# Attention output turned on TensorE, query and weight casts on ScalarE, four and four row buffers, six setup buffers, wide routing operations

## What was changed

Setup: `wide` has six buffers in place of two, each with a semaphore of its own; all eight weight splits stand inside the key and value steps; the turned input is stored in halves.

Attention: TensorE turns the split output into a score slot, and ScalarE copies it out, in place of a DMA; ScalarE makes the queries' and weights' high parts and scales the weights' scales, in place of GpSimd; the exponent waits for all maxima of its piece before the first segment; `probs` has four buffers in place of three and `rows` four in place of five.

Projections and routing: the value projections stand between the query and key projections, and ScalarE evicts them without their bias, which is added to the turned context in the stream; the running sums go by groups of four tiles; the sixteen rounds of comparison, product and sum become one of each, in bfloat16.

```diff
-        wide = sb("wide", [P, 2, KT, CH])
+        wide = sb("wide", [P, NW, KT, CH])        # NW = 6
...
-                if n >= 2:
-                    sp.wait_ge(s["wide_free"], n - 1)
+                if n >= NW:
+                    sp.wait_ge(s["wide_free"], n - NW + 1)
...
                 elif e[0] == "k":
+                    if n < 3:
+                        wide_high(2 + 2 * n)
                     keys(n)
                 else:
                     values(n)
                     if n < 3:
-                        wide_high(2 + n)
-            for n in range(5, 8):
-                wide_high(n)
+                        wide_high(3 + 2 * n)
...
-        NS, NP, NR, NPT = 3, 3, 5, 6
+        NS, NP, NR, NPT = 3, 4, 4, 6
...
+        def split(k):
+            return [k - LAG - 1] if 0 <= k - LAG - 1 <= LAST else []
...
-        for u in range(len(UNITS)):
-            USES += [("piece", 2 * u), ("piece", 2 * u + 1)]
-            if u in ASK:
-                USES.append(("ask", ASK[u]))
+        for k in range(STEPS):
+            if k <= LAST:
+                USES += [("piece", 2 * k), ("piece", 2 * k + 1)]
+                if k in ASK:
+                    USES.append(("ask", ASK[k]))
+            USES += [("turn", u) for u in split(k)]
...
-                sp.dma_start_transpose(oT[:, u % 3, 0:w], orow[:, u % 2, 0:w * DH]).then_inc(s[f"ot_in{u % 3}"], 16)
...
-                    own(pool.tensor_tensor(straight, straight, crossed, ALU.add))
-                    own(pool.tensor_copy(high, straight))
+                    pool.tensor_tensor(straight, straight, crossed, ALU.add).then_inc(s["q_summed"], 1)
                 else:
+                    pool.wait_ge(s["q_high"], m + 1)
...
+            def turn_output(u):
+                w = 2 * len(sides(u))
+                n = USE["turn", u]
+                pe.wait_ge(s["o_split"], u + 1)
+                slot_free(pe, n)
+                for i in range(w):
+                    ins = pe.transpose(turned(n)[:, P * i:P * (i + 1)], orow[:, u % 2, DH * i:DH * (i + 1)], ident16[:])
+                ins.then_inc(s["o_turned"], 1)
...
                 for u in weighed(k):
                     weigh(u)
+                for u in split(k):
+                    turn_output(u)
...
+                act.wait_ge(s["negmax_ready"], max(MAXES[u, e] for e, k0, k1, c0 in segments(u, p)))
                 for e, k0, k1, c0 in segments(u, p):
-                    act.wait_ge(s["negmax_ready"], MAXES[u, e])
...
+            def take_turned(u):
+                w = 2 * len(sides(u)) * DH
+                act.wait_ge(s["o_turned"], u + 1)
+                if u >= 3:
+                    act.wait_ge(s["y_step"], u - 2)
+                act.copy(oT[:, u % 3].rearrange("p i n -> p (i n)")[:, 0:w], turned(USE["turn", u])[:, 0:w]).then_inc(s["ot_in"], 1)
+
+            def queries_high(m):
+                w = CH * len(GROUPS[ASKS[m][0]])
+                act.wait_ge(s["q_summed"], m + 1)
+                act.copy(qT[0][:, m % 3, 0:w], qraw[:, 0:w]).then_inc(s["q_high"], 1)
...
             for k in range(STEPS + 1):
+                if k - 4 in ASK:
+                    queries_high(ASK[k - 4])
+                if k - 2 in FIELDS:
+                    weights_high(*FIELDS[k - 2])
+                if k in FIELDS and FIELDS[k][1] == 0:
+                    scale_block(FIELDS[k][0])
                 for g in finished(k - 1):
                     take_tiles(g)
+                for u in split(k - 1):
+                    take_turned(u)
...
+            for n in range(2 * KT * NC):
+                project(n)
+                if n >= 1:
+                    for t in VALUES_AT(n):
+                        values(t)
+                if n == 11:
+                    places()
...
-                if n == 5:
+                for t in VALUES_AT(n):
+                    act.wait_ge(s["v_done"], t + 1)
+                    act.copy(mem.v1[:, t, :, 0:HD], VALUES[t % 2].rearrange("p (h d) -> p h d", d=HD)).then_inc(s["v_free"], 1)
+                if n == 0:
                     act.wait_ge(s["shifted"], 1)
                     act.activation(prob[:], prob[:], ACT.Exp).then_inc(s["exped"], 1)
...
-            own(v.tensor_copy(seen[:, 1, :], mask[:, 0, :]))
-            for t in range(2, NT):
-                own(v.tensor_tensor(seen[:, t, :], seen[:, t - 1, :], mask[:, t - 1, :], ALU.add))
+            own(v.tensor_reduce(fours[:], mask[:].rearrange("p (g a) e -> p g e a", a=TPC), AX.X, ALU.add))
+            own(v.tensor_copy(seen[:, 1, :], fours[:, 0, :]))
+            for g in range(2, NC):
+                own(v.tensor_tensor(seen[:, g, :], seen[:, g - 1, :], fours[:, g - 1, :], ALU.add))
...
+            own(v.tensor_tensor(hit[:], eids, idxf[:].rearrange("p t (k a) -> p t k a", a=1).broadcast_to([P, NT, TOPK, E]),
+                                ALU.is_equal))
...
-            for t in range(NT):
-                own(v.tensor_tensor(hit[:], ..., ALU.is_equal))
-                own(v.tensor_tensor(hit2[:], hit[:], ..., ALU.mult))
-                own(v.tensor_reduce(posk[:, t, :], hit2[:], AX.X, ALU.add))
-                v.wait_ge(s["v_done"], t + 1)
-                v.tensor_tensor(mem.v1[:, t, :, 0:HD], ..., ALU.add).then_inc(s["v_free"], 1)
+            own(v.tensor_scalar(pos[:], LP[:], float(CAP), None, ALU.min))
+            own(v.tensor_tensor(hit[:], hit[:], pos[:].rearrange("p t (a e) -> p t a e", a=1).broadcast_to([P, NT, TOPK, E]), ALU.mult))
+            own(v.tensor_reduce(posk[:], hit[:], AX.X, ALU.add))
...
-                act.copy(cT[:, n % 2], TR[:]).then_inc(s["cT_ready"], 1)
+                for k in range(KT):
+                    half = slice(2 * P * k, 2 * P * (k + 1))
+                    act.activation(cT[:, n % 2, half], TR[:, half], ACT.Identity, bias=bv[:, k:k + 1]).then_inc(s["cT_ready"], 1)
```

More of the change, by code:

```diff
@@ L91, in setup_phase @@
         sem = lambda n: ctx.enter_context(nc.semaphore("s0_" + n))
+        NW = 6
         xn = sb("xn0", [P, NT, D])
@@ L109, in setup_phase @@
         VP = [ps(f"VP{i}", [P, CH]) for i in range(2)]
-        names = ("x_in0 x_in1 const_in rope_in wide_in0 wide_in1 wide_scaled wide_high wide_free x_out pool dve rstd_ready both_ready stat_ready "
+        names = ("x_in0 x_in1 const_in rope_in wide_scaled wide_high wide_free x_out pool dve rstd_ready both_ready stat_ready "
                  "xn_ready xg_ready turned high g_low x_low k_done k_free k_turned k_high v_done v_high v_out")
-        s = {n: sem(n) for n in names.split()}
+        s = {n: sem(n) for n in [f"wide_in{i}" for i in range(NW)] + names.split()}
         block = ctx.enter_context(nc.Block())
@@ L140, in load_wide @@
             def load_wide(n):
-                if n >= 2:
-                    sp.wait_ge(s["wide_free"], n - 1)
+                arrived = s[f"wide_in{n % NW}"]
+                if n >= NW:
+                    sp.wait_ge(s["wide_free"], n - NW + 1)
                 if n < 4:
                     for q in range(4):
-                        sp.dma_start(wide[:, n % 2, :, P * q:P * (q + 1)],
-                                     io["Wq"][4 * n + q].rearrange("(k p) n -> p k n", p=P)).then_inc(s[f"wide_in{n % 2}"], 16)
+                        sp.dma_start(wide[:, n % NW, :, P * q:P * (q + 1)],
+                                     io["Wq"][4 * n + q].rearrange("(k p) n -> p k n", p=P)).then_inc(arrived, 16)
                 else:
                     rows = slice(4 * DH * (n - 4), 4 * DH * (n - 3))
-                    sp.dma_start(wide[:, n % 2].rearrange("p k n -> p (k n)").rearrange("p (h c) -> p h c", h=4),
-                                 io["Wo"][rows, :].rearrange("(h d) c -> d h c", d=DH)).then_inc(s[f"wide_in{n % 2}"], 16)
+                    sp.dma_start(wide[:, n % NW].rearrange("p k n -> p (k n)").rearrange("p (h c) -> p h c", h=4),
+                                 io["Wo"][rows, :].rearrange("(h d) c -> d h c", d=DH)).then_inc(arrived, 16)
             load_wide(0)
@@ L156, in _ @@
             sp.dma_start(sin[:], io["sin"]).then_inc(s["rope_in"], 16)
-            for n in range(2, 6):
+            for n in range(2, 8):
                 load_wide(n)
[L159 to L164, removed]
+            for half in range(2):
+                sp.wait_ge(s["x_low"], NT // 4 * (half + 1))
+                for part in range(2):
+                    now = slice(N // 2 * half, N // 2 * (half + 1))
+                    sp.dma_start(mem.xTd[part][:, :, now], xT[part][:, :, now]).then_inc(s["x_out"], 16)
+            sp.wait_ge(s["x_out"], 4 * 16)
+            sp.sem_inc(s["x_low"], -(NT // 2))
         def wide_parts(n):
-            src = wide[:, n % 2]
+            src = wide[:, n % NW]
             if n < 4:
@@ L276, in _ @@
                     keys_low(n)
-            v.sem_inc(s["v_high"], -NC)
+            for n in ("turned", "high"):
+                v.sem_inc(s[n], -NT)
+            v.sem_inc(s["k_free"], -3 * NC)
```

(126 more changed lines are left out.)

8 lines of the change are left out of this document (2 added, 6 removed).

## The program it belongs to

```python
xn = layernorm(x)
# layer 0, attention: 16 heads of 128 columns, one key and value head, rotary positions, causal
q, k = rotate(heads(xn0 @ Wq)), rotate(xn0 @ Wk)          # xn0 = layernorm(xn) * gamma
s = softmax(causal(q k^T / sqrt(128))) @ (xn0 @ Wv) @ Wo
# layer 0, feed-forward: 4-bit weights with one scale for 32, hidden size 2048
f = (gelu(xn @ Wg^T) * (xn @ Wu^T)) @ Wd^T
x = x + s * silu(f)
xn = layernorm(x)
# layer 1, attention: 16 heads of 16 columns, biases, alibi, causal
s = softmax(causal(q k^T / 4 + alibi)) @ (xn @ Wv + bv) @ Wo + bo
# layer 1, mixture: 64 experts of 96, the 8 best per row, at most 64 rows in each expert
f = moe(xn)
x = x + s * silu(f)
```

## The kernel as it stood

| what | value |
|---|---|
| span: PE, DVE, ACT, POOL busy | 1939.4, 1771.9, 1252.1, 1056.5 |
| 400 to 600: PE, DVE, ACT, POOL busy | 182.42, 194.84, 128.70, 137.13 |
| 600 to 800: PE, DVE, ACT, POOL busy | 182.62, 192.72, 132.66, 131.05 |
| 400 to 800: POOL scales and casts of weights (L568, L572) | 7.0 and 13.2 |
| 1060 to 1120: the subtraction L711 | 20.63 for 17 instructions |
| 1420 to 1560: PE, DVE, ACT, POOL busy | 79.52, 91.18, 35.74, 60.03 |

### Profiler output for the unedited kernel

How to read it: one execution, slowest core, us unless ns; L and a number is a source line. 1 busy time by engine, 2 the same in 40 slices (tenths; PEclk the granted TensorE clock), 3 DMA queues, 4 the chain that set the end, 5 groups by cost and what they waited for, 6 DMA issues and landing times. The chain is left out here.

```text
span 2284.3 us, 43252 instructions
## 1 busy us (share of the span) xinstructions
PE 1939.4 (85%) x17023; PEld 1251.0 (55%) x17023; DVE 1771.9 (78%) x2708; ACT 1252.1 (55%) x1674; POOL 1056.5 (46%) x899
## 2 busy tenths in 40 slices
PE   4499999999998999999689999655888999988786
PEld 3267777777766777777555555332335455543332
DVE  6489999999999999999387776596875655567752
ACT  4577666666666666666234443410454555457575
POOL 2456666676666667664110000527770000028773
PEclk9799999999999999999899999875999999999897
DMA  4399999999999999999850000117207544722321
GB/s 129 103 166 174 170 172 162 171 165 168 165 167 163 169 163 168 167 168 169 170 207 0 0 0 0 64 66 189 67 14 160 137 122 119 159 86 86 90 80 53
DMA packets 750408, 282.69 MB, mean 124 GB/s; under 512 B 683234, under 2 KB 738582, under 8 KB 748554
## 3 DMA queue, kind: packets, MB, share of 16 engines
q1 hardware_dynamic: 737930, 254.89, 56.9%
q0 software_dynamic: 12288, 25.21, 3.8%
HBM read 82.64 MB, written 46.33 MB: 56 GB/s over the span
## 5 line engine op out<-in xcount | busy, mean ns | idle before, releaser
L711 DVE TENSOR_TENSOR a_rows<-a_probs,a_rows 128x1024 f16<-128x1024 f32 x272 | 526.1, 1973 | 6.3 <-ACT a_rows L758 5.7
L1629 DVE TENSOR_REDUCE s_pmax<-s_MX 128x1 f32<-128x512 f32 (+3 forms) x640 | 366.2, 607 | 183.9 <-PE s_MX L1400 90.5
L750 ACT ACTIVATE a_probs<-a_S,a_negmax 128x1024 f32<-128x1024 f32 (+7 forms) x384 | 316.8, 863 | 322.6 <-DVE a_negmax L696 167.7
L1549 ACT ACTIVATE s_PT<-s_ST 128x1024 f32<-128x1024 f32 (+3 forms) x320 | 278.5, 895 | 287.6 <-PE s_ST L1422 177.0
L628 PE MATMUL a_S<-k_part,acc 128*128 128x512 f16 (+3 forms) x1920 | 386.2, 349 | 11.6 <-POOLq L562 6.4
L647 PE MATMUL a_O<-v_part,x 128*128 128x129 f16 x4368 | 276.5, 225 | 41.7 <-DVE a_out L705 30.6
L647 PEld LDWEIGHTS a_O<-v_part,x 128*128 128x128 f16 x4368 | 265.4, 100 | 51.4 <-DVE a_out L705 37.9
L1400 PE MATMUL s_MX<-s_ks,s_qs 102*128 102x512 bf16 (+3 forms) x640 | 226.0, 374 | 74.9 <-DVE s_pmax L1629 52.8
L694 DVE TENSOR_REDUCE a_piecemax<-a_S 128x1 f32<-128x1024 f32 (+7 forms) x256 | 252.7, 987 | 42.2 <-PE a_S L628 31.4
L758 ACT CAST a_rows<-a_probs 128x1024 f16<-128x1024 f32 x272 | 271.9, 1048 | 19.5 <-DMA x<-a_rows 11.4
L628 PEld LDWEIGHTS a_S<-k_part,acc 128*128 128x128 f16 x1920 | 174.0, 98 | 160.8 <-ACT a_probs L750 7.6
(11 more groups left out here) (210 smaller groups left out, 3286.2 us busy)
## 6 DMA issues: line engine op xcount, KB each, us to landing
xe<-zeros SPq DMA_DIRECT2D x8, 1024.0 KB, 17.2
s_rows<-xe SPq DMA_DIRECT2D x32, 256.0 KB, 3.1
ye<-s_res SPq DMA_DIRECT2D x32, 256.0 KB, 2.2
s_qs<-qd SPq DMA_DIRECT2D x96, 64.0 KB
s_wgu<-in_gate SPq DMA_DIRECT2D x32, 192.0 KB, 3.2
s_wgu<-in_up SPq DMA_DIRECT2D x32, 192.0 KB, 3.9
s_wd<-in_down SPq DMA_DIRECT2D x32, 192.0 KB, 4.2
s_ks<-kd SPq DMA_DIRECT2D x18, 256.0 KB
```

What stands on the lines that cost most here:

```text
L711: v.tensor_tensor(rows[:, n % NR, HALF:], probs[:, n % NP, :], rows[:, n % NR, 0:HALF], ALU.subtract).then_inc(s["rows_low"], 1)
L750: ins = act.activation(probs[:, n % NP, here], S[USE["piece", n] % NS][:, here], ACT.Exp, bias=negmax[:, u % 4, e:e + 1])
L1549: act.activation(PT[:, u % 2, 2 * pr:2 * pr + 2, q0:CH], ST[pr][:, :, q0:CH], ACT.Exp).then_inc(s["exp_done"], 1)
L1629: ins = v.tensor_reduce(pmax[:, j % 2, hd, tt, r:r + 1], MX[n % 2][:, 0:w], AX.X, ALU.max)
```

## On the chip

The kernel now needs 3.2% less time.

The changed kernel takes 2213.95 us (median of four runs, 2210.7 to 2216.53) against 2288.06 us: a ratio of 0.9677, with a 95% interval of 0.9659 to 0.9694, 74 us less. The profiled execution took 2213.66 us and has a span of 2211.8 us.

| program | before | after | difference |
|---|---|---|---|
| setup | 81.7 | 76.2 | -5.5 |
| layer 0 attention | 1053.7 | 1008.8 | -44.9 |
| layer 0 feed-forward | 293.8 | 292.5 | -1.3 |
| layer 1 projections and routing | 117.0 | 95.7 | -21.3 |
| layer 1 stream | 738.1 | 738.6 | +0.5 |

What follows compares the result with a forecast made beforehand. Each stage had its own limit: setup a wait before TensorE's first query projection, routing VectorE's chain, attention VectorE, 97% busy and slowed by GpSimd. 2288 - 14 - 28 - 15 = 2231 us, range 2190 to 2264.

Steps and rivals of the forecast that it cites:

- Attention, 15 us forecast: Layer 0 attention, 1,050 us, VectorE 97% busy: less GpSimd work shortens VectorE's subtraction; 15 us of gain counted after costs.
- The gross gain of 40 us: Attention: query casts (24.9 us) and weight work (20.2 us) leave GpSimd, saving 16 us per 400, some 40 over the stage.
- I leave 15 us of the 40: Attention: of some 40 us gained, 15 are kept, against a lost score slot and four more TensorE transposes per unit.
- The lost slot: Attention: the turned output takes one of three score slots in every unit, so scores wait for the previous unit's exponent.
- the fourth probability buffer: Attention: said to end much of ScalarE's 65.4 us wait for the subtraction; no gain of its own was given.
- The four transposes: Attention: TensorE, 91% busy, gets four more transposes per unit, a cost without a size of its own.
- Setup, 14 us forecast: Setup: six buffers and earlier weight splits take 14 us off the 22.6 us wait before TensorE's first query projection.
- Routing, 28 us forecast: Routing ahead of layer 1, a chain on VectorE: shorter sums, evictions moved off VectorE and an earlier exponent give 28 us.
- The running sums: Routing: fourteen running sums on VectorE (13.3 us) become a few steps, about 11 us less.
- the earlier exponent: Routing: the exponent comes five projections earlier; part of the 28 us, without a size of its own.
- The wide operations: Routing: three operations in sixteen rounds (10.9, 11.1, 11.0 us) become three wide ones, some 10 us each; small gain.
- The way to slower: Attention: the lost score slot stalls each of 136 units by 1 us, giving 2382 us; slower had chance 0.07.

## Review

### Why the time came out inside the range, though each of its three terms was off

The main cause of the 74 us is the work taken off GpSimd in layer 0's attention. With setup and routing alone changed the kernel took 2259.88 us and the attention stage 1054.3 us; with the casts and scales moved to ScalarE as well, the stage took 1019.9 us, 34 less; with all of the change 1008.8 us. With the casts put back on GpSimd and all else changed, the stage took 1045.7 us, and with GpSimd repeating casts that nobody reads, 1044.5 us. Setup and routing are the next 26 us (2259.88 against 2285.8 us for the kernel before, timed beside it), and the turn on TensorE together with the exchange of buffers (four and four in place of three and five) another 11.

The prediction was 2231 us, 2190 to 2264, and faster: that was right. Its sum was 57 us of gain (14 in setup, 28 in routing, 15 in attention) where 74 were measured, and each of the three terms was off: attention gave 30 us more, setup and routing 15 us less. That the sum missed by only 17 us is in part luck, since these errors cancel by half.

- **Attention, 15 us forecast, 44.9 measured.** The mechanism was right: VectorE limits the stage, and GpSimd's work stretches its subtraction. The gross gain of 40 us came from the mean, 94 us of lengthening for 268 us of GpSimd work. In fact the casts taken off alone cut the subtraction by 64.6 us over the stage (531.7 to 467.1 us busy), and the stage by 34, since VectorE then idles (in 200 to 1000 us it is busy 755 us in place of 777). TensorE is no full limit there either: it is busy 755 us too, and waits 45 us for slots, VectorE's results, turned rows and ScalarE's copies of the projection's output. So the 40 came near by two errors, too little cut from the subtraction and all of it counted as time. The step that failed is "I leave 15 us of the 40", 25 us taken off for the lost score slot and TensorE's four transposes: with the exchange of buffers the turn gained 11 us instead.
- **The lost slot.** The loss is real but the change pays for it itself. With three probability and five row buffers and everything else as changed, the stage took 1051.4 us: the exponent waits 98.9 us for the subtraction, holds its slot, and TensorE waits 53.0 us for slots. With four and four it waits 4.3. With the output turned by a DMA the same exchange is worth 0.7 us (1019.9 against 1019.2). The prediction set the fourth probability buffer down as a gain of its own, without a number; in these kernels the exchange is the condition on which the turn costs nothing. The two rings were only changed together, so what the fourth probability buffer does by itself stays open.
- **The four transposes.** TensorE took 21.2 us for 220 of them in 400 us, some 0.4 us a unit, and the turn still gained 10 us of stage (1019.2 to 1008.8, buffers four and four in both). The traces show where: with the DMA doing the turn, TensorE waited in 800 us 17.2 us for VectorE's result and 19.1 for turned probability rows, and ScalarE 104.9 for rows to be emptied and 33.0 for the weights' scales to be loaded; with the turn on TensorE these are 0.8, none, 4.1 and 7.2, and the DMA engines' busy share, as the profile counts it, is 0.87 to 0.90 in place of 1.02 to 1.04.
- **Setup, 14 us forecast, 5.5 measured.** The gap in front of the first query projection did go from 22.6 to 11.3 us. But the splits that had stood behind the key and value steps now stand inside them, on ScalarE ahead of copies that TensorE's next step needs, and TensorE's last value step ended at 64.9 us in place of 59.0: it waited 10.2 us for VectorE's copies of the turned input in place of 6.9, and its key matmuls took 10.1 us in place of 7.4. The forecast counted the gap and not the steps. This is read from the traces; no kernel had the splits moved alone.
- **Routing, 28 us forecast, 21.3 measured.** The running sums gave 10.5 us (14.8 to 4.3) and the earlier exponent 10.2 (VectorE's wait 11.74 to 1.52), near the forecast. The wide operations were forecast at 10 us each and took 8.69, 4.96 and 8.69. What was missed is a new wait: TensorE's counts come after twelve projections in its order, and VectorE stands 11.73 us for them. By the trace 4.75 us of it are the attention stage's mechanism the other way round: VectorE's wide comparison, with two SBUF inputs, made a GpSimd subtraction of 1.16 us last 9.28 us, ScalarE waited 5.95 us for that, and TensorE 4.75 us for ScalarE. An estimate for the comparison comes from the Trainium skill, "VectorE: DVE Perf Modes", section "The TRN2 errata — SBUF-src ops pay a fixed extra latency per instruction": its formula for a float32 tensor_tensor add, (N+151)/0.96 ns, gives 8691 ns at N = 8192 and 1224 ns at 1024. The 8.69 us of the comparison and the undisturbed subtraction's 1.2 us agree with it.
- **The way to slower** (1 us of slot stall in each of 136 units, 2382 us) did not come. The kernel that comes nearest to it is the one with three and five buffers and the turn on TensorE: 42.6 us more of stage than the change, 0.3 us a unit.

Left open: whether the counts placed earlier among the projections, or a comparison in shorter pieces, would take the 11.73 us away, and how far the attention stage could still shrink with TensorE 97% busy; neither was tried.

### What to carry to other kernels

Where VectorE is the limit, look at the shortest and the mean time of its widest operation with two SBUF operands: if the timeline shows GpSimd's operations across the long ones, the difference is likely GpSimd's doing, and casts that a free ScalarE can take (here 66% busy) can be worth far more than GpSimd's own path suggests (34 us of stage here). The other way round, before making such a VectorE operation very long (8.69 us here), look at what GpSimd has to do meanwhile and who waits for it. A buffer and the user of a scarce slot belong together: count for every slot what its holder waits for, since an exchange of buffers that is worth nothing in one design (0.7 us) decides in another (42.6 us). When work moves out of a tail into the steps ahead of it, add what it costs these steps.

### What the runs showed of the hardware that was not expected

The marginal price of GpSimd's work is higher than the mean. In 200 to 1000 us of the kernel before, 210 subtractions of 2078 ns lie 0.86 us above the undisturbed 1219 ns (the median after), 180 us for 537 us of GpSimd work: 0.34. Between before and after this lengthening fell from 1.72 to 1.15 us a unit (105 and 110 units), and GpSimd's work from 5.11 to 4.19: 0.6 us of VectorE for each us taken away. The kernel with setup and routing alone changed and the one with the casts moved as well give 0.6 too (1.74 to 1.19 us a unit, for 5.08 to 4.19 of GpSimd). Half of the subtractions of the changed kernel are undisturbed (median 1219 ns, longest 3383), where the median before was 1945. TensorE's granted clock in the same stretch was 0.97 to 0.98 before, when it waited 44.8 us for VectorE's results, and 1.00 after (2.4 GHz). The clock is not what shortened the stage: with the casts back on GpSimd and all else changed it was 1.00 as well, and the stage took 1045.7 us.
